# Scalings of the new key and of two heads' probabilities on ACT, with query transposes later, in an attention over cached keys

**Profile.** The page is one execution under the profiler, slowest core; times in us unless marked ns, Lnnn a source line. Parts: engine busy times, 40 slices in busy tenths (PEclk is TensorE's granted clock), DMA queues, the critical chain, the costliest instruction groups (busy, mean ns, idle before and its releaser), DMA issues.

```text
span 1686.5 us, 24392 instructions
## 1 busy us (share of the span) xinstructions
PE 1557.2 (92%) x7931; PEld 1207.0 (72%) x7931; DVE 976.0 (58%) x1947; ACT 874.0 (52%) x2234; POOL 807.6 (48%) x1006
## 2 busy tenths in 40 slices
PE   7799999999538999999999999999999999999996
PEld 5546766765227877877877877877887887787784
DVE  2423233232536766766766676676676676676664
ACT  1302231220226666666666666666666666666663
POOL 5400000000356566566666666656666666666551
PEclk7799999999859999999999999999999999999999
DMA  7705556300264334334333333333333333333321
GB/s 195 196 17 163 175 175 181 106 1 0 100 237 126 93 123 116 91 118 123 91 118 116 98 116 105 110 108 108 115 96 116 113 98 117 110 104 105 91 66 51
DMA packets 193851, 189.06 MB, mean 112 GB/s; under 512 B 142346, under 2 KB 147467, under 8 KB 191683
## 3 DMA queue, kind: packets, MB, share of 16 engines
q1 hardware_dynamic: 191266, 183.99, 37.1%
q0 software_dynamic: 2464, 3.57, 0.9%
HBM read 176.51 MB, written 44.56 MB: 131 GB/s over the span
## 4 chain that ended last, share of the span: by engine, by line
PE 40%; POOL 12%; DVE 11%; issue 4%; ACT 2%; DMA 1%; POOLq 0%; ACTq 0%; SPq 0%
PE banks L925 13%; PE banks L927 11%; PE banks L926 11%; DVE k_normed L1272 5%; POOL factor L1197 4%; PE banks L987 3%; DVE probs L1233 3%; POOL roped L1182 3%; DVE pT L1255 2%; POOL roped L1186 2%; PE banks L1009 2%; POOL crossed L1184 1%; POOL crossed L1183 1%; ACT kv_new L1053 1%; POOL ss_eps L1195 1%
## 5 line engine op out<-in xcount | busy, mean ns | idle before, releaser
L1255 DVE TENSOR_TENSOR pT<-banks,pT 128x512 fp32r<-128x512 f32 x320 | 214.6, 686 | 158.4 <-ACT pT L1078 153.7
L1078 ACT CAST pT<-banks 128x512 fp32r<-128x512 f32 x320 | 186.8, 584 | 226.1 <-PE banks L987 226.0
L1042 ACT ACTIVATE probs<-probs,stat 128x640 f32<-128x640 f32 x256 | 211.9, 829 | 167.7 <-DVE stat L1233 167.7
L925 PE MATMUL banks<-w,xb 128*128 128x512 f32 (+1 forms) x512 | 196.9, 385 | 39.3 <-DVE w L1225 38.0
L1233 DVE CUSTOM_DVE_ANT_0 probs<-banks,row,factor 128x640 f32<-128x640 f32 x256 | 220.8, 881 | 18.2 <-PE banks L927 12.9
L987 PEld LDWEIGHTS banks<-const,probs 128*128 128x128 f32 x1280 | 154.8, 140 | 67.1 <-DVE probs L1248 31.5
L987 PE MATMUL banks<-const,probs 128*128 128x128 f32 x1280 | 195.8, 276 | 4.7 <-DVE probs L1248 3.8
L925 PE MATMUL banks<-pT,v 128*128 128x512 f32 x320 | 150.2, 470 | 35.1 <-DVE pT L1255 34.3
L1182 POOL TENSOR_TENSOR roped<-kv_new,row 128x128 f32<-128x128 f32 x64 | 51.7, 808 | 258.9 <-ACT kv_new L1053 258.9
L927 PE MATMUL banks<-w,xb 128*128 128x512 f32 (+1 forms) x512 | 175.3, 342 | 0.0
L926 PE MATMUL banks<-w,xb 128*128 128x512 f32 (+1 forms) x512 | 175.0, 342 | 0.0
(11 more groups left out here) (204 smaller groups left out, 3687.4 us busy)
## 6 DMA issues: line engine op xcount, KB each, us to landing
row<-row_scratch SPq DMA_DIRECT2D x64, 576.0 KB, 3.8
kv_scratch<-in_L_cond_kv_pages SPq DMA_DIRECT2D x128, 256.0 KB, 3.1
xb<-x_scratch SPq DMA_DIRECT2D x64, 512.0 KB, 4.7
w_raw<-in_L_cond_weights SPq DMA_DIRECT2D x80, 256.0 KB, 3.2
k_raw<-kv_scratch SPq DMA_DIRECT2D x64, 256.0 KB, 3.3
v_raw<-kv_scratch SPq DMA_DIRECT2D x64, 256.0 KB, 2.8
row_scratch<-rows SPq DMA_DIRECT2D x8, 576.0 KB, 3.0
x_scratch<-xs SPq DMA_DIRECT2D x8, 512.0 KB, 2.6
```

Of the source, the lines that this page charges most:

```text
L925: pe.matmul(dst, w[0], x[0], start=start, stop=False)
L1042: nc.scalar.activation(probs[:, h, :], probs[:, h, :], ACT.Exp, bias=stat[:, h:h + 1], scale=-1.0, accum_out=sums[:, 0, h:h + 1]).then_inc ...
L1078: nc.scalar.copy(pT[g % 2][:, 0, :], PT[g % 2]).then_inc(pt_hi, 1)
L1255: nc.vector.tensor_tensor(pT[g % 2][:, 1, :], PT[g % 2], pT[g % 2][:, 0, :].bitcast(fp32), ALU.subtract).then_inc(pt_lo, 1)
```

**Old kernel.**

| what | value |
|---|---|
| median of 3 runs | 1688.88 us (1684.33 to 1689.07) |
| profiled execution, its own time | 1688.18 us |
| its span in the trace | 1686.5 us |
| mean granted TensorE clock (share of full) | 0.969 |
| busy, whole span: PE / DVE / ACT / POOL | 1557.2 / 976.0 / 874.0 / 807.6 us |
| busy from 1000 to 1182.2 us: PE / DVE / ACT / POOL | 177.15 / 126.41 / 119.73 / 116.98 us |
| start of the second chunk's product with the values, two units in turn | 1014.44 us, 1032.65 us |

**Computes.**

```python
q, k, v = x @ Wq.T, x @ Wk.T, x @ Wv.T          # 8 batches x 128 rows; 32 query heads, 8 key heads of 128
q, k = rope(rmsnorm(q, q_norm_w), pos), rope(rmsnorm(k, k_norm_w), pos)
k_all = concatenate([kc, k], axis=1)            # 512 cached and 128 new keys
v_all = concatenate([vc, v], axis=1)
scores = where(valid, einsum('bqhd,bkhd->bhqk', q, k_all) * SCALE, -1e30)   # 4 query heads to a key head
probs = softmax(scores, axis=-1)
o = einsum('bhqk,bkhd->bqhd', probs, v_all)
return x + einsum('bse,de->bsd', o.reshape(bsz, seqlen, HQ * D), Wo)
```

**Patch.** The scaling of the next unit's new key moves from DVE, where it stood between the first and second lo parts of the probabilities, to ACT, behind the third hi part. Of the four scalings of probabilities, heads 1 and 3 move to ACT, behind the exponentials and ahead of the copy of the new key and value. TensorE transposes the next queries after the fifth chunk of probabilities rather than before the third product with values, and computes the fourth scores before the second half of the key and value projection. DVE writes the lo part of the output after the first two masked scores of the next slot, not ahead of them, and the lo part of the queries behind the fifth lo part of the probabilities. ACT squares two of the four new query heads after the hi part of the output.

```diff
@@ tensor engine
                 if c == 0:
-                    pe.wait_ge(scaled, REP * (u + 1))
+                    pe.wait_ge(scaled, REP // 2 * (u + 1))
+                    pe.wait_ge(scaled_by_act, REP // 2 * (u + 1))
...
                 scores(u, 2)
+                scores(u, 3)
                 project_kv(u + 1, range(2, C))
-                scores(u, 3)
                 for j in range(REP):
                     project_out(u - 1, j)
...
                 turn_probs(u, 3)
-                turn_queries(u + 1)
                 values(u, 2)
                 turn_probs(u, 4)
+                turn_queries(u + 1)
                 project_q(u + 2, 3)
@@ scalar engine
+            def scale_probs(u, h):
+                act.wait_ge(inverse, REP * u + h + 1)
+                nc.scalar.activation(probs[:, h, :], probs[:, h, :], ACT.Copy, scale=sums[:, 1, h:h + 1]).then_inc(scaled_by_act, 1)
...
+            def scale_keys(u):
+                act.wait_ge(factors, u + 1)
+                act.wait_ge(k_roped, u + 1)
+                if u >= 1:
+                    act.wait_ge(qt_filled, u)
+                nc.scalar.activation(k_normed[:, :], roped[:, REP, :], ACT.Copy, scale=factor[u % 2][:, 4:5]).then_inc(k_scaled, 1)
...
                 for h in range(REP):
                     exps(u, h)
+                scale_probs(u, 1)
+                scale_probs(u, 3)
                 new_keys(u + 1)
                 split_cache(u + 1)
                 probs_hi(u, 0)
                 probs_hi(u, 1)
                 probs_hi(u, 2)
+                scale_keys(u + 1)
...
                 probs_hi(u, 3)
+                probs_hi(u, 4)
                 queries_hi(u + 1)
-                probs_hi(u, 4)
                 new_queries(u + 2)
-                query_squares(u + 2)
+                query_squares(u + 2, range(0, 2))
                 output_hi(u)
+                query_squares(u + 2, range(2, REP))
@@ vector engine
-            def scale_keys(u):
-                nc.vector.tensor_scalar(k_normed[:, :], roped[:, REP, :], factor[u % 2][:, 4:5], None, ALU.mult).then_inc(k_scaled, 1)
...
                 masked_scores(u, 0)
                 masked_scores(u, 1)
+                output_lo(u - 1)
+                masked_scores(u, 2)
                 inverse_sum(u, 0)
-                masked_scores(u, 2)
+                masked_scores(u, 3)
                 scale_probs(u, 0)
                 inverse_sum(u, 1)
-                masked_scores(u, 3)
-                scale_probs(u, 1)
                 inverse_sum(u, 2)
                 scale_probs(u, 2)
                 inverse_sum(u, 3)
-                scale_probs(u, 3)
                 add_out(u - 1)
                 probs_lo(u, 0)
-                scale_keys(u + 1)
                 probs_lo(u, 1)
                 probs_lo(u, 2)
...
                 probs_lo(u, 3)
+                probs_lo(u, 4)
                 queries_lo(u + 1)
-                probs_lo(u, 4)
-                output_lo(u)
```

More of the change, by code:

```diff
@@ L830, in attention @@
         exp_done, pt_hi, o_hi = sem("exp_done"), sem("pt_hi"), sem("o_hi")
-        masked, inverse, scaled = sem("masked"), sem("inverse"), sem("scaled")
+        masked, inverse, scaled, scaled_by_act = sem("masked"), sem("inverse"), sem("scaled"), sem("scaled_by_act")
         k_scaled, qt_lo, pt_lo, o_lo, out_added = sem("k_scaled"), sem("qt_lo"), sem("pt_lo"), sem("o_lo"), sem("out_added")
@@ L1043, in exps @@
                                          accum_out=sums[:, 0, h:h + 1]).then_inc(exp_done, 1)
+            def scale_probs(u, h):
+                if not unit(u):
+                    return
+                act.wait_ge(inverse, REP * u + h + 1)
+                nc.scalar.activation(probs[:, h, :], probs[:, h, :], ACT.Copy, scale=sums[:, 1, h:h + 1]).then_inc(scaled_by_act, 1)
             def new_keys(u):
@@ L1113, in output_hi, with query_squares @@
                 nc.scalar.copy(oT[:, 0, :], OUT).then_inc(o_hi, 1)
-            def query_squares(u):
+            def scale_keys(u):
                 if not unit(u):
                     return
-                act.wait_ge(q_copied, u + 1)
+                act.wait_ge(factors, u + 1)
+                act.wait_ge(k_roped, u + 1)
                 if u >= 1:
[L1120 to L1123, removed]
+                    act.wait_ge(qt_filled, u)
+                nc.scalar.activation(k_normed[:, :], roped[:, REP, :], ACT.Copy, scale=factor[u % 2][:, 4:5]).then_inc(k_scaled, 1)
+            def query_squares(u, heads):
+                if not unit(u):
+                    return
+                if heads[0] == 0:
+                    act.wait_ge(q_copied, u + 1)
+                    if u >= 1:
+                        act.wait_ge(q_squared, u)
+                    if u >= 2:
+                        act.wait_ge(factors, u - 1)
+                for h in heads:
                     last = nc.scalar.activation(squares[:, h, :], q_new[:, h, :], ACT.Square, accum_out=ss[u % 2][:, h:h + 1])
-                last.then_inc(q_squared, 1)
+                if heads[-1] == REP - 1:
+                    last.then_inc(q_squared, 1)
             for i in range(6):
```

**After the run.** Change in run time: -1.7%.

| what | before | changed |
|---|---|---|
| median of 4 runs | 1688.97 us | 1660.71 us (1659.11 to 1661.37) |
| ratio, 95% interval | | 0.9832 (0.9806 to 0.9859) |
| profiled execution: its own time, span | 1688.18, 1686.5 us | 1661.22, 1659.5 us |
| busy, whole span: PE / DVE / ACT / POOL | 1557.2 / 976.0 / 874.0 / 807.6 us | 1519.1 / 822.3 / 979.1 / 787.0 us |
| one unit | 18.21 us | 17.79 us |

The kernel is 28.3 us faster, three times the forecast 9 us, and just inside the range of 1660 to 1700 us. A unit is 0.42 us shorter; times 64 that is 27 us.

The account below looks back on a forecast made before the run. TensorE was taken to be nearly the whole of 64 units, one every 18.22 us. Terms -0.65 - 0.2 + 0.7 = -0.15 us a unit, times 64 about -9 us, gave 1680 us, between 1660 and 1700.

Parts of the forecast that it names:

- 0.65 us gained from the key's move: Before the second product with values: moving the new key's scaling to ACT removes its wait, about 0.65 us a unit.
- 0.2 us gained at the last chunks: At the reordered last chunks of probabilities: 0.2 us more gained a unit.
- 0.7 us lost because ACT scales probabilities first: At the first product with values: it waits for a later first copy of probabilities, coming about 0.7 us later.
- the 0.47 us of idle time that it showed: TensorE's idle time before the second product of probabilities and values, whose subtraction on DVE comes late: 0.47 us.
- 1.4 us had been forecast: On ACT, ahead of the new key and value copy: two 128x640 scalings, 0.7 us each, 1.4 us together.
- not 0.6 us: On ACT: the fourth exponential ends about 0.6 us earlier, as masking no longer has the output's subtraction ahead of it.
- not 0.8 us: On ACT, behind the two scalings and the copy of key and value: first copy of probabilities about 0.8 us later.
- The way to the slower side: ACT scalings cost 0.83 us, second waits for its inverse sum: first product 1.0 us later, 1698 us; slower's chance 0.27.

**Why the prediction was right in direction and too small in size.**

The change has two parts that gain and one that costs, and they were timed apart. Moving only the key's scaling from DVE to ACT takes the kernel from 1688.25 to 1639.12 us. The new orders alone take it to 1636.7 us, and both together to 1606.05 us; their gains of 49 and 52 us overlap, since both shorten the wait of the same product. The two scalings of probabilities on ACT then lift it to 1660.71 us. So the measured gain of 28 us is a gain of 82 us, of which the scalings give back 55 us. With these scalings in place the key's move is worth 26 us: put back on DVE, the kernel takes 1686.66 us.

The prediction added up three terms for a unit: 0.65 us gained from the key's move, 0.2 us gained at the last chunks, 0.7 us lost because ACT scales probabilities first. Below, product 1 to product 5 are the products of the five chunks of probabilities with the values.

- That the key's scaling on DVE held up product 2 was right. From product 1 to product 2 TensorE took 2.56 us before and 1.91 us after, 0.65 us less. With the key alone moved the stretch is 1.92 us. How the forecast came to 0.65 us from the 0.47 us of idle time that it showed was not said, and no row stood behind its 0.2 us for the last chunks.
- The prediction gave this wait to the key's move alone. The new orders by themselves also shorten that stretch, to 2.21 us, since the exponentials, the key and its factors all come earlier.
- That ACT, scaling first, delays product 1 was right. It came 0.64 us later after the start of the scores (11.00 against 10.36 us); 0.7 us had been forecast. Two scalings held ACT for 1.44 us; 1.4 us had been forecast. The exponentials ended 0.79 us earlier, not 0.6 us, so that the copy of key and value came 0.65 us later, not 0.8 us. With all four scalings on DVE product 1 does not wait, and the stretch from the first transposes to it falls from 3.16 to 2.32 us.
- The step that failed is the size of the two gains, 0.65 us for the key and 0.2 us for the last chunks: they were 0.76 and 0.30 us. They left out that a product which starts late also takes longer. With product 2 in time, its first matmul was followed by the next after 0.24 us instead of 0.34 us, and from product 2 to product 4 0.11 us fell away (3.62 to 3.51 us). Product 5 came 0.17 us sooner after product 4 (0.86 to 0.69 us; 0.68 us with the orders alone), and its way to the scores shrank by another 0.13 us (0.82 to 0.69 us).
- The sum goes up with these: -0.76 - 0.30 + 0.64 = -0.42 us a unit, times 64 -27 us, against 28.3 us measured. The forecast was -0.15 us. Of the missing 0.27 us the two slow starts are 0.24 us (0.11 and 0.13 us); the rest is 0.06 us less lost at product 1 and 0.03 us less gained at product 5's wait. The forecast was the small difference of larger terms, so errors of 0.1 us made it three times too small.
- The way to the slower side, scalings of 0.83 us each with a wait between them, did not come: one scaling shows 0.815 us, but starts lie 0.72 us apart.

That the slower start belongs to the wait is seen in each part by itself. With the key alone moved, product 2 loses both wait and slow start, while product 5 keeps both. With the orders alone it is the other way round: product 5 loses them, and product 2 still waits 0.20 us and takes 3.63 us to product 4. In the kernel before, the weight loads of both begin together with the product, after waiting 0.92 and 0.44 us for a lo part from DVE; in the changed kernel that of product 2 begins 0.23 us ahead of it.

**What to carry to other kernels.**

Time every part of a change by itself where parts add work to one engine and take it from another: here the best kernel, at 1606.05 us, is the change without its two scalings of probabilities on ACT. Ask of an operation that moves not how busy its new engine is, but what stands behind it in that engine's fixed order. Behind the key's scaling ACT still waited 0.43 us for the fourth transposes, so its 0.41 us delayed nothing that TensorE needed. Behind the two scalings of probabilities stood the first hi part, which TensorE was about to need, and it came 0.65 us later than before. When a wait goes, count the slow first matmul behind it as well, about 0.1 us here.

**What the runs showed of the hardware.**

The key's scaling takes 1.28 us on DVE for 128x128 elements and 0.41 us on ACT, while a scaling of 128x640 on DVE takes 0.55 us. In the three kernels with the key on DVE (the kernel before, the orders alone, the changed kernel with the key put back) the steady part shows it starting 0.06 to 0.07 us after an operation of POOL that takes 1.26 to 1.28 us, and ending 0.08 to 0.09 us after it: with the orders alone POOL runs from 1022.85 to 1024.12 us, DVE from 1022.91 to 1024.20 us. The other way round, POOL's first product of the new key with its table takes 0.81 us where it starts during a scaling of probabilities on DVE and 0.47 us where none runs (median of 64 each, before and changed). The Trainium skill, page "SBUF — State Buffer", section "Who interferes with whom", says that a DVE operation in a two-port mode and one of POOL exclude each other for a whole instruction, the one that comes second waiting. Both cases agree with it: 1.28 us for the operation of DVE that came second, 0.81 instead of 0.47 us for that of POOL. By this reading the key's 1.28 us on DVE were mostly waiting, since the end of POOL's factors let both operations start. That is argued and not shown: no run timed the key's scaling on DVE without an operation of POOL beside it.
